# Order of column halves in the small products, and a halved cubic in stage 0, of an RK4 recurrence

**Profiler page.** How to read it: one execution, slowest core, us unless ns; L and a number is a source line. 1 busy time by engine, 2 the same in 40 slices (tenths; PEclk the granted TensorE clock), 3 DMA queues, 4 the chain that set the end, 5 groups by cost and what they waited for, 6 DMA issues and landing times.

```text
span 1584.8 us, 94518 instructions
## 1 busy us (share of the span) xinstructions
PE 1229.1 (78%) x33045; PEld 1065.0 (67%) x33045; DVE 1426.0 (90%) x12185; ACT 1218.7 (77%) x8073; POOL 1173.5 (74%) x3842
## 2 busy tenths in 40 slices
PE   5777777777777778777777777787777777777876
PEld 4666666666666666666666666666666666666665
DVE  6999999898999999998999989999999999999997
ACT  5777777777777777777777777777777777777776
POOL 3777777777777777777777777777777777777775
DMA  1000000000000000000000000000000000000000
GB/s 49 4 17 17 17 17 4 17 17 17 17 6 15 17 17 17 17 4 17 17 17 17 4 17 17 17 17 8 13 17 17 17 17 4 17 17 17 10 5 15
DMA packets 9750, 23.89 MB, mean 15 GB/s; under 512 B 548, under 2 KB 552, under 8 KB 9272
## 3 DMA queue, kind: packets, MB, share of 16 engines
q1 hardware_dynamic: 9272, 17.86, 4.4%
HBM read 9.47 MB, written 8.39 MB: 11 GB/s over the span
## 4 chain that ended last, share of the span: by engine, by line
DVE 64%; ACT 26%; issue 8%; DMA 0%; PE 0%; ACTq 0%; POOL 0%; DVEq 0%
ACT t_hilo L316 16%; DVE pre L505 16%; DVE t_hilo L481 13%; DVE rough L513 11%; DVE tf_ps L496 5%; ACT tf_ps L319 4%; DVE q_all L476 4%; DVE r_new L509 4%; DVE tf_ps L494 3%; DVE q_raw L523 3%; DVE y_nat L532 2%; DVE q_ps L523 2%; DVE t_lo_top L481 2%; ACT hd L304 2%; ACT q_v L311 1%
## 5 line engine op out<-in xcount | busy, mean ns | idle before, releaser
L245 PE MATMUL g_ps<-t_hilo,w_lo 128*128 128x16 f16 x12288 | 575.6, 176 | 150.4 <-ACT t_hilo L316 141.4
L245 PEld LDWEIGHTS g_ps<-t_hilo,w_lo 128*128 128x128 f16 x12288 | 472.5, 105 | 227.9 <-ACT t_hilo L316 223.3
L316 ACT ACTIVATE t_hilo<-rough 128x32 f16<-128x32 f32 x2048 | 409.9, 227 | 262.3 <-DVE rough L513 188.3
L250 PE MATMUL g_ps<-t_hilo,w_hi 128*128 128x32 f16 x12288 | 505.3, 189 | 0.0
L250 PEld LDWEIGHTS g_ps<-t_hilo,w_hi 128*128 128x128 f16 x12288 | 408.9, 105 | 8.5
L245 PE MATMUL g_ps_odd<-t_hilo,w_lo 128*128 128x16 f16 x4096 | 259.8, 177 | 186.6 <-ACT t_hilo L316 182.5
L481 DVE CUSTOM_DVE_ANT_1 t_hilo<-tf_ps,t_hilo 128x32 f16<-128x32 f32 x2048 | 307.3, 188 | 100.0 <-ACT tf_ps L319 33.4
L245 PEld LDWEIGHTS g_ps_odd<-t_hilo,w_lo 128*128 128x128 f16 x4096 | 188.5, 106 | 263.3 <-ACT t_hilo L316 263.3
L513 DVE SCALAR_TENSOR_TENSOR rough<-g_ps,pre 128x32 f32<-128x32 f32 x1536 | 269.4, 190 | 2.0 <-PE g_ps L250 0.4
L505 DVE SCALAR_TENSOR_TENSOR pre<-tf_ps,base 128x32 f32<-128x32 f32 x1536 | 220.0, 184 | 18.0 <-DVE tf_ps L496 0.2
L427 POOL TENSOR_SCALAR r<-r_new,r_bounds 128x64 f32<-128x64 f32 x255 | 99.3, 389 | 176.7 <-DVE r_new L509 176.7
(11 more groups left out here) (81 smaller groups left out, 2473.5 us busy)
## 6 DMA issues: line engine op xcount, KB each, us to landing
x_nat<-in_x SPq DMA_DIRECT2D x32, 256.0 KB
out<-y_nat SPq DMA_DIRECT2D x32, 256.0 KB
c_nat<-in_L_cond_coupling SPq DMA_DIRECT2D x1, 1024.0 KB, 5.4
cond_nat<-in_cond SPq DMA_DIRECT2D x1, 32.0 KB, 5.0
bias_nat<-in_L_cond_bias SPq DMA_DIRECT2D x1, 2.0 KB
```

What stands on the lines that cost most here:

```text
L245: return pe.matmul(g_ps(n, j // HJ)[:, j % HJ, 1, :], w_lo[:, k, j * P:(j + 1) * P], t_hilo[n % 2][:, k, 0, :], start=(j % HJ == 0 and k = ...
L250: return pe.matmul(g_ps(n, j // HJ)[:, j % HJ, :, :], w_hi[:, k, j * P:(j + 1) * P], t_hilo[n % 2][:, k, :, :], start=False, stop=(k == J ...
L316: act.activation(t_hi(n, h), half(rough, h), ACT.Tanh, scale=one_over_s).then_inc(th_ready[h], 1)
```

**Old kernel.**

- median of 3 runs: 1587.33 us (1586.39 to 1587.99)
- profiled execution, its time / its span: 1587.05 / 1584.8 us
- busy: DVE / PE / ACT / POOL: 1426.0 (90%) / 1229.1 (78%) / 1218.7 (77%) / 1173.5 (74%)
- chain that ended last: DVE 64%, ACT 26%, issue 8%
- DVE `pre` L505, half width, mean: 184 ns
- DVE `rough` L513, half width, mean: 190 ns
- granted TensorE clock: 1.0 of full speed

**Task.**

```python
def _derivative(q, p, drive, coupling, bias):
    i_couple = jnp.tanh(q) @ coupling.T
    dq = q - q ** 3 / 3.0 - p + drive + i_couple + bias
    dp = EPSILON * (q + ALPHA - BETA * p)
    return (dq, dp)
# 256 steps, one after the other; the state is 16 x 512
q_next = clip(q + DT / 6.0 * (dq1 + 2 * dq2 + 2 * dq3 + dq4), -20, 20)   # p likewise
```

**Modification.** In `couple`, the small products of each half of the inputs (kh) are issued for column half 1 first and then for column half 0. The bank that alternates by stage is now that of half 1, and half 0 has one bank, so its first small product waits for `close_small` of half 0 (`q_ready[0]`). The large products keep their order, half 0 first. In stage 0 alone (`HALVED = (0,)`) the cubic is two half-width instructions in place of one of full width, each with a semaphore of its own, and each half of `prepare` waits for its half.

```diff
-        g_banks = [[ps("g_ps0"), ps("g_ps0_odd")], [ps("g_ps1")]]
+        g_banks = [[ps("g_ps0")], [ps("g_ps1"), ps("g_ps1_odd")]]
...
-                    for jh in range(2):
-                        if kh == 0 and jh == 1:
+                    for jh in (1, 0):
+                        if kh == 0 and jh == 0:
                             pe.wait_ge(q_ready[jh], n + 1)
...
-            def cubic(n, k, step):
-                dve.wait_ge(sq_ready, n + 1)
+            def cubic(n, k, step, h, of):
+                if h == 0 or k not in HALVED:
+                    dve.wait_ge(sq_ready, n + 1)
                 if k == 0:
-                    dve.wait_ge(q_clipped, step + 1)
-                    ins = dve.scalar_tensor_tensor(a_ps, q_ps, TOP_SQUARE if step else 3.0e38, q0_of(step), ALU.min, ALU.mult)
+                    if h == 0:
+                        dve.wait_ge(q_clipped, step + 1)
+                    ins = dve.scalar_tensor_tensor(of(a_ps), of(q_ps), TOP_SQUARE if step else 3.0e38, of(q0_of(step)),
+                                                   ALU.min, ALU.mult)
...
-                ins.then_inc(a_ready, 1)
+                ins.then_inc(a_ready[h], 1)
...
             def prepare(n, k, step):
-                dve.wait_ge(a_ready, n + 1)
...
-                dve.wait_ge(ready, step + 1)
                 for h in range(2):
+                    if k in HALVED and h == 0:
+                        dve.wait_ge(a_ready[0], len(HALVED) * step + HALVED.index(k) + 1)
+                    elif k in HALVED or h == 0:
+                        dve.wait_ge(a_ready[1], n + 1)
+                    if h == 0:
+                        dve.wait_ge(ready, step + 1)
...
-                    cubic(n, k, step)
+                    if k in HALVED:
+                        cubic(n, k, step, 0, lambda ap: half(ap, 0))
+                        cubic(n, k, step, 1, lambda ap: half(ap, 1))
+                    else:
+                        cubic(n, k, step, 1, lambda ap: ap)
```

More of the change, by code:

```diff
@@ L154, in build @@
         rough_ready, q_ready, th_ready, tf_ready = sems("rough_ready"), sems("q_ready"), sems("th_ready"), sems("tf_ready")
-        tl_ready, a_ready, closable = sems("tl_ready"), sem("a_ready"), sems("closable")
+        tl_ready, a_ready, closable = sems("tl_ready"), sems("a_ready"), sems("closable")
         sq_ready = sem("sq_ready")
@@ L344, in _ @@
                 square(sq, q_ps)
-                act.wait_ge(a_ready, n + 2)
+                act.wait_ge(a_ready[1], n + 2)
                 scaled(t["q1_m"], q_ps, TWICE_R2[2]).then_inc(q1_m_ready, 1)
@@ L356, in _ @@
                 scaled(t["z"], t["eq"], THIRD).then_inc(z_ready, 1)
-                act.wait_ge(a_ready, n + 3)
+                act.wait_ge(a_ready[1], n + 3)
                 scaled(t["q2_v"], q_ps, R_GAIN[3]).then_inc(q2_v_ready, 1)
@@ L472, in _ @@
                                          ALU.add).then_inc(weights_taken, 1)
+            HALVED = (0,)
             def clip_q(step):
@@ L488, in first_base @@
                                          ALU.add).then_inc(base0_up_ready, 1)
-            def cubic(n, k, step):
-                dve.wait_ge(sq_ready, n + 1)
+            def cubic(n, k, step, h, of):
+                if h == 0 or k not in HALVED:
+                    dve.wait_ge(sq_ready, n + 1)
                 if k == 0:
-                    dve.wait_ge(q_clipped, step + 1)
-                    ins = dve.scalar_tensor_tensor(a_ps, q_ps, TOP_SQUARE if step else 3.0e38, q0_of(step), ALU.min, ALU.mult)
-                else:
-                    ins = dve.scalar_tensor_tensor(a_ps, sq, -LAST_EDGE if k == K - 1 else -3.0, q_ps, ALU.add, ALU.mult)
-                ins.then_inc(a_ready, 1)
+                    if h == 0:
+                        dve.wait_ge(q_clipped, step + 1)
+                    ins = dve.scalar_tensor_tensor(of(a_ps), of(q_ps), TOP_SQUARE if step else 3.0e38, of(q0_of(step)),
+                                                   ALU.min, ALU.mult)
+                else:
+                    ins = dve.scalar_tensor_tensor(of(a_ps), of(sq), -LAST_EDGE if k == K - 1 else -3.0, of(q_ps),
+                                                   ALU.add, ALU.mult)
+                ins.then_inc(a_ready[h], 1)
             def prepare(n, k, step):
-                dve.wait_ge(a_ready, n + 1)
                 on, ready = ((t["base0_up"], base0_up_ready), (t["base1"], base_ready[1]), (t["base2"], base_ready[2]),
                              (t["base3"], base_ready[3]))[k]
-                dve.wait_ge(ready, step + 1)
                 for h in range(2):
+                    if k in HALVED and h == 0:
[4 more added lines that the diff above has]
+                        dve.wait_ge(ready, step + 1)
                     dve.scalar_tensor_tensor(half(pre, h), half(a_ps, h), LAST_CUBE if k == K - 1 else -H * G_TIMES[k] / 3.0,
```

**After the run.** Change in run time: -0.23%.

The changed kernel takes 1583.41 us (median of 14 runs, 1582.53 to 1584.24) against 1586.93 us before (14 runs, 1586.39 to 1587.99). The ratio is 0.9977, with a 95% interval of 0.9969 to 0.9986. That is 3.5 us saved, less than half of the 7.8 us between the first median of the kernel before (1587.33 us) and the forecast of 1579.5.

A forecast was written before the change was run, and what follows sets the result against it. The prediction took the kernel as one serial chain of 1,024 stages of about 1.5 us through VectorE, ScalarE and TensorE. About 7 us from the cubic and at most 1 us from the order gave 1579.5 us, range 1571 to 1587.5.

The forecast's parts named there:

- Halving the cubic shortens stage 0 by 0.03 us: Stage 0 on VectorE: first `pre` starts before the whole cubic ends; 0.03 us x 224 steps, about 7 us saved.
- The reason given for 0.03 and not 0.04 us: Stage 0: VectorE gains 0.04 us until `rough`, but TensorE's large products, ending at 800.82, allow only about 0.03 us.
- One step in eight gives the gain back: Steps where ScalarE also takes a chunk of x after stage 0: the tanh hides the gain, leaving 224 steps.
- The new order of the small products is worth at most 1 us: TensorE, stages 2 and 0: a wait goes, but large products start no earlier; at most 0.005 us a stage.
- the sum had two terms: Whole kernel: about 7 us from the halved cubic and at most 1 us from the new order of small products.
- The way in which it was to end slower: Extra VectorE instruction with semaphore wait outweighs overlap by about 0.02 us a step, 1592 us; slower by over 0.2%: 0.08.

**Why the prediction was right on the cubic and wrong in its sum.**

The forecast was 1579.5 us, 7.8 us saved, in a range of 1571 to 1587.5; measured were 1583.41 us against 1586.93, 3.5 us saved. The cause of the saving is the halved cubic, which shortens stage 0 and is worth 7.5 us in the medians of the stages. The cause of what is missing is the one more VectorE instruction in each step: it moves the places where VectorE pauses, and 3.1 us come back by that.

- **Halving the cubic shortens stage 0 by 0.03 us: right.** It was argued that `pre` of the first half, the instruction behind the cubic, need not wait for the whole cubic. The trace after has it 0.23 us after the cubic's start instead of 0.26, and the median of stage 0 is 1573 ns instead of 1606. With the halved cubic alone, and the products in the order and banks of before, the kernel took 1583.76 us against 1587.09, so it is the whole of the result.
- **The reason given for 0.03 and not 0.04 us: wrong, and the size came right by luck.** VectorE was to gain 0.04 us, and the end of TensorE's large products was to allow only 0.03 of it, as `rough` of the second half, which reads them, would have to wait. But the two `rough` of stage 0 still take 0.29 us together, so the second one waits for nothing. It starts 0.057 us after the last large product ends, and 0.038 us is what it needs in the stages where it waits; from 0.090 us before the change the cap would have allowed 0.05 us. VectorE itself gained only 0.03, as the first `pre` came 0.01 us later than forecast.
- **One step in eight gives the gain back: right.** Where ScalarE also takes a chunk of x after stage 0, it was to hide the gain. There stage 0 is 33 ns shorter and stage 1 is 33 ns longer (1520 to 1553 ns), as the tanh waits behind that work. 33 ns in 255 steps less 33 ns in 31 is 7.4 us; the stage medians of the two traces add up to 7.5 us, where the prediction had 7.
- **The new order of the small products is worth at most 1 us: right, and it is nothing.** They do lose their wait for q (0.66 us to 0.60 in stage 2). But the large products start 0.06 us after VectorE's correction is done, in both kernels. With the new order and banks alone, the cubic left whole, the kernel took 1587.15 us against 1587.09.
- **The step that failed: the sum had two terms, 7 us for the cubic and at most 1 us for the order, and put the one more VectorE instruction at nothing beyond its own place in stage 0.** It also moves all that follow. VectorE pauses for some 0.3 us at 128th instructions of its program, places that come 110 times or so in the loop, and a pause is free where VectorE has slack and costs up to its full length where it has none, above all in stage 0. With 55 instructions in a plain step 23 pauses cost 5.5 us; with 56, 35 pauses cost 8.5 us. This is the main cause of the missing gain: 7.5 us from the cubic, less 3.1 us for the pauses (8.55 less 5.46 unrounded), and 0.2 us for other stages, leave 4.2 us in the loop of the two traces, and the runs show 3.5 us. The 0.7 us between these is not traced to a cause; the setup ahead of the loop varies by as much (21.3 to 22.3 us).
- **That the places of the instructions cost this time was shown with idle instructions at the start of the program,** where VectorE waits for the first DMA. Four of them ahead of the kernel before made it 4.6 us slower (1591.68 us against 1587.09; 45 costly pauses, 9.5 us). Eight ahead of the changed kernel made it 2.0 us faster (1581.45 us against 1583.41; 32 costly pauses, 6.2 us). The times forecast for the two from the cost of each place in the traces were 1591 and 1580.6 us. What VectorE does in such a pause is not shown; a packet of its instruction queue starts at nearly each of the places, mostly behind the pause.
- **The way in which it was to end slower did not come about,** but it was near the point: the extra instruction was to cost more than the overlap gives, about 0.02 us in each step, for 1592 us. A cost came, 0.012 us a step on average, but in 12 more costly pauses, and it was smaller than the gain.

What the trace before already held: groups of VectorE with idle time put down to "issue", which the profile cannot explain, and single stages 0 that are 0.3 us too long, seven of them 23 steps apart from step 65 to step 203.

**What to carry to other kernels.**

In a long unrolled chain of short instructions, compare stages by their medians and look at the outliers separately: the medians say what a change does, and the outliers show where its instructions have moved the pauses. A difference of 0.1 to 0.3% between two such kernels can come from that alone (2.0 and 4.6 us here), so measure each with a few idle instructions put ahead, before a change is called worth its gain or not. And before a wait is taken out, look at what starts the work behind it: the small products were freed of theirs, and the large ones started no earlier.

**What the runs showed of the hardware.**

- VectorE pauses at 128th instructions of its program. Where it shows, the stage is 0.05 to 0.36 us longer; of some 110 places in the loop, 23 to 45 did. Four idle instructions at the start, where VectorE waits anyway, moved the time by 4.6 us of 1587.
- The granted TensorE clock was 0.504 of full speed (the lower level, 1.2 GHz) in some runs of the changed kernel and 1.0 (2.4 GHz) in others, as in those of the kernel before, and the time did not follow it: 1583.65 and 1583.01 us at 0.504, 1584.04 and 1582.53 us at 1.0. The 16 large products of a stage take 0.61 us in the profile at either (0.613 us in the median of stage 2 in both traces). What chooses the level is not shown by these runs.
- Two half-width instructions on VectorE, one behind the other, take 0.29 us where a single one of full width takes 0.23, and a third one that needs only the first half starts 0.03 us earlier (0.23 us for 0.26). Here halving paid because the next instruction would have waited for the whole.
